# Tile 3's blocks and the first weight's low parts move to GpSimd; VectorE moves one more tile and loads its numbers one tile ahead

## The diff under test

GpSimd makes the blocks of tile 3, which VectorE made, and then, after the first weight's identity, the four low-part chunks of that weight. VectorE copies tile 14 from PSUM as well as 11 and 13, so ScalarE copies one tile less; ScalarE's first high chunk comes after tile 8 instead of 9. The row `meta` of a tile holds the adapter that starts at the next tile, and VectorE reads a whole row of four numbers with one load, one tile ahead, where it read single numbers just before their use. The first product waits for the first weight's low parts chunk by chunk, not for all four.

```diff
@@ -32,16 +32,16 @@
 
 
 LAST = NAT - 1
-TO_DVE = (11, 13)
+TO_DVE = (11, 13, 14)
 TO_ACT = tuple(n for n in range(LAST) if n not in TO_DVE)
 
 
-BY_POOL = (0, 1, 4, 6, 9, 11, 13)
+BY_POOL = (0, 1, 3, 4, 6, 9, 11, 13)
 BY_DVE = (0,) + tuple(n for n in range(NAT) if n not in BY_POOL)
-POOL_FIRST = 7
-
-
-HI_AFTER = {9: 1, 10: 3, 12: 4}
+POOL_FIRST = 8
+
+
+HI_AFTER = {8: 1, 10: 3, 12: 4}
 
 
 H_ALL = 0
@@ -58,7 +58,7 @@
 T_END = T_W1 + CONDS * CH
 
 
-M_START, M_PLACE, M_NEW, M_WIDTH = 0, 1, 2, 4
+M_START, M_PLACE, M_NEXT, M_WIDTH = 0, 1, 2, 4
 
 
 def build(nc, x, head, eye, tab, w0, out):
@@ -177,7 +177,7 @@
             return eng.value_load(totals[0:1, at:at + 1], min_val=least, max_val=largest)
 
         def new_place(eng, t):
-            return eng.value_load(meta[0:1, t, M_NEW:M_NEW + 1], min_val=0, max_val=ADAPTERS - 1)
+            return eng.value_load(meta[0:1, t - 1, M_NEXT:M_NEXT + 1], min_val=0, max_val=ADAPTERS - 1)
 
         def chunk(c):
             return slice(c * STEPS, (c + 1) * STEPS)
@@ -323,6 +323,10 @@
             pool.wait_ge(eye_added, CHUNKS)
             for n in BY_POOL[POOL_FIRST:]:
                 block(n)
+            for c in range(CHUNKS):
+                pool.wait_ge(w_hi_ready, c + 1)
+                nc.gpsimd.tensor_tensor(chunk_of(w_lo, 0, c), chunk_of(w_raw, 0, c),
+                                        chunk_of(w_hi, 0, c).bitcast(F32), ALU.subtract).then_inc(w_split, 1)
             pool.wait_ge(meta_ready, 1)
             pool.wait_ge(pool_block, len(BY_POOL))
             n_used = total(pool, 1, 1, ADAPTERS)
@@ -444,6 +448,7 @@
 
             v.memset(zeros[:], 0.0).then_inc(zeros_set, 1)
             v.memset(u_raw[:, :, ROWS:U_COLS], 0.0).then_inc(raw_end_zeroed, 1)
+            emptied = mark(v.memset(meta[:], 0))
 
             def block(n):
                 diagonal_of(n, v, ENG.DVE).then_inc(dve_block, 1)
@@ -510,20 +515,19 @@
                 v.tensor_tensor(chunk_of(w_lo, k, c), chunk_of(w_raw, k, c),
                                 chunk_of(w_hi, k, c).bitcast(F32), ALU.subtract).then_inc(w_split, 1)
 
-            def lo_first(c):
-                dve.wait_ge(w_hi_ready, c + 1)
-                chunk_lo(0, c)
-
-            def lo_of(t):
-
-                k = new_place(dve, t)
+            def row(t):
+
+                start, _, following, _ = fours(ENG.DVE, meta[:].rearrange("o t m -> o (t m)"), M_WIDTH * t, ROWS - CH)
+                return start, nc.s_assert_within(following, 0, ADAPTERS - 1)
+
+            def lo_of(k):
+
                 with dve.If(k > 0):
                     for c in range(CHUNKS):
                         dve.wait_ge(w_hi_ready, k * CHUNKS + (c + 1))
                         chunk_lo(k, c)
 
-            def split(t):
-                start = dve.value_load(meta[0:1, t, M_START:M_START + 1], min_val=0, max_val=ROWS - CH)
+            def split(t, start):
                 if t >= U_RING:
                     dve.wait_ge(z_ready, t - U_RING + 1)
                 raw = u_raw[:, :, bass.ds(start, P)]
@@ -537,6 +541,7 @@
 
             dve.wait_ge(rows_ready, 1)
             v.tensor_copy(used[:], rows_ps[0:1, 64:64 + ADAPTERS]).then_inc(used_ready, 1)
+            after(emptied)
             filled = mark(v.tensor_copy(meta[:, :, M_START:M_START + 2].rearrange("o t v -> o v t"),
                                         rows_ps[0:1, 0:2 * MAX_TILES].rearrange("o (v t) -> o v t", v=2)))
             spared = mark(v.scalar_tensor_tensor(spare[:], slots_ps[0:1, 0:ALL_SLOTS], 0.0,
@@ -547,20 +552,18 @@
             after(based)
             mark(v.scalar_tensor_tensor(out_row[:], spare[:], float(CH), bases[:], ALU.mult, ALU.add))
             after(rose)
-            final = mark(v.tensor_tensor(meta[:, 1:, M_NEW], meta[:, 1:, M_PLACE], risen[:, 1:], ALU.mult))
+            final = mark(v.tensor_tensor(meta[:, :MAX_TILES - 1, M_NEXT], meta[:, 1:, M_PLACE], risen[:, 1:], ALU.mult))
 
             after(final)
             v.memset(risen[:, 0:1], 0.0).then_inc(meta_ready, 1)
             for n in BY_DVE[2:]:
                 block(n)
-            out_of_psum(11)
-            lo_first(0)
-            lo_first(1)
-            out_of_psum(13)
-            lo_first(2)
-            lo_first(3)
-
-
+            for n in TO_DVE:
+                out_of_psum(n)
+
+
+            n_tiles = total(dve, 0, MIN_TILES, MAX_TILES)
+            (_, new), (start, following) = row(0), row(1)
             at = fours(ENG.DVE, pos_row, SLOTS * LAST, ROWS - CH)
             dve.wait_ge(u_ready, LAST + 1)
             for j in range(SLOTS):
@@ -576,25 +579,26 @@
             dve.wait_ge(u_hi_chunk, CHUNKS // 2)
             dve.wait_ge(u_hi_ready, 1)
             v.tensor_tensor(by_chunk(u_lo[:, 0, :]), raw, high.bitcast(F32), ALU.subtract).then_inc(u_split, 1)
-            lo_of(1)
-            n_tiles = total(dve, 0, MIN_TILES, MAX_TILES)
-
-            def step(t):
-                split(t + 1)
-                if t + 2 < MAX_TILES:
-                    lo_of(t + 2)
-
-            def step_from(t):
-                if t + 1 == MAX_TILES:
-                    return
-                with dve.If(n_tiles > t + 1):
-                    step(t)
-                    step_from(t + 1)
+
+            def step(t, now, later):
+
+                split(t, now)
+                if t + 1 < MAX_TILES:
+                    ahead = row(t + 1)
+                    lo_of(later)
+                    return ahead
+
+            def step_from(t, now, later):
+                with dve.If(n_tiles > t):
+                    ahead = step(t, now, later)
+                    if t + 1 < MAX_TILES:
+                        step_from(t + 1, *ahead)
                     dve.sem_inc(ended, 1)
 
-            for t in range(MIN_TILES - 1):
-                step(t)
-            step_from(MIN_TILES - 1)
+            lo_of(new)
+            for t in range(1, MIN_TILES):
+                start, following = step(t, start, following)
+            step_from(MIN_TILES, start, following)
             dve.sem_inc(ended, 1)
 
         @prog.tensor
@@ -643,7 +647,6 @@
 
                 if t == 0:
                     k = 0
-                    pe.wait_ge(w_split, CHUNKS)
                 else:
                     k = pe.value_load(meta[0:1, t, M_PLACE:M_PLACE + 1], min_val=0, max_val=ADAPTERS - 1)
                     pe.wait_ge(w_split, k * CHUNKS + CHUNKS)
@@ -654,10 +657,9 @@
                 u = t % U_RING
                 for c in range(CHUNKS):
                     of = slice(c * P, (c + 1) * P)
-                    if t == 0 and c < CHUNKS // 2:
-                        pe.wait_ge(u_hi_chunk, c + 1)
-                    if t == 0 and c == CHUNKS // 2:
-                        pe.wait_ge(u_hi_ready, 1)
+                    if t == 0:
+                        pe.wait_ge(u_hi_chunk, c + 1) if c < CHUNKS // 2 else pe.wait_ge(u_hi_ready, 1)
+                        pe.wait_ge(w_split, c + 1)
                     nc.tensor.matmul(z_ps[t % 2][:], u_hi[:, u, of], chunk_of(w_hi, k, c), start=(c == 0), stop=False)
                     nc.tensor.matmul(z_ps[t % 2][:], u_hi[:, u, of], chunk_of(w_lo, k, c), start=False, stop=False)
                 pe.wait_ge(u_split, t + 1)
```

## The program it belongs to

```
x = x + einsum('bsi,boi->bso', x, weight[itok_B_3_7])     # 512x512 weights, adapter 3..7 of 8
x = x + einsum('bct,bcd->bdt', x, weights[itok_B_0_15])   # 32x32 weights, 16 of them
```

## The kernel as it stood

| | |
|---|---|
| time, median of 3 runs | 82.11 us (81.96 to 82.31) |
| profiled execution: its time / its span | 82.31 us / 80.5 us |
| TensorE matmul busy | 69.9 us (87%) |
| VectorE busy | 48.5 us (60%) |
| ScalarE busy | 33.8 us (42%) |
| GpSimd busy | 20.7 us (26%) |
| VectorE idle before tile high parts (L530), "issue" | 10.8 us |
| TensorE idle before products (L661), for a weight's low part | 2.0 us in three waits |
| TensorE idle before mixes (L624), for VectorE's blocks | 2.2 us in two waits |
| granted TensorE clock, mean | 0.992 |

### Its profile

One profiled execution on the slowest core, in us unless ns is written; L12 is line 12 of the kernel. 1 busy time (PEld: TensorE's weight loads), 2 busy tenths in 40 slices (PEclk: granted clock), 3 DMA queues, 4 the chain that ended last, 5 costly groups with the idle time before them and its releaser, 6 DMA issues.

```text
span 80.5 us, 2134 instructions
## 1 busy us (share of the span) xinstructions
PE 69.9 (87%) x362; PEld 56.2 (70%) x362; DVE 48.5 (60%) x142; ACT 33.8 (42%) x102; POOL 20.7 (26%) x59
## 2 busy tenths in 40 slices
PE   3969759999969599789999999999999979999900
PEld 1228659999947288478888888888888748888600
DVE  3487768895996448956569655553936965550000
ACT  5103618899890492202087202228439220222020
POOL 6448873260096694029000000000000000000000
PEclk9999999999999999999999999999999999999996
DMA  0799999999999045993333443443244344135414
GB/s 0 180 367 314 376 394 373 376 404 408 411 401 360 24 106 132 273 331 87 84 78 98 104 104 92 100 118 83 71 105 122 76 108 114 46 89 143 124 25 119
DMA packets 7874, 14.74 MB, mean 183 GB/s; under 512 B 1648, under 2 KB 1840, under 8 KB 7856
## 3 DMA queue, kind: packets, MB, share of 16 engines
q1 hardware_dynamic: 7280, 13.12, 51.2%
q0 software_dynamic: 288, 1.05, 4.3%
q10 hardware_dynamic: 288, 0.39, 1.4%
HBM read 9.84 MB, written 4.72 MB: 181 GB/s over the span
## 4 chain that ended last, share of the span: by engine, by line
PE 59%; DVE 14%; issue 9%; DVEq 6%; ACTq 4%; ACT 2%
PE z_ps L661 15%; PE z_ps L662 15%; PE z_ps L666 15%; PE u_ps L624 10%; PE u_ps L606 3%; DVE w_lo L510 3%; ACT z_tile L383 2%; ACTq L387 2%; DVE blocks L200 2%; DVEq L526 2%; DVE u_raw L505 2%; DVE u_hi L530 1%; ACTq L180 1%; DVEq L180 1%; DVE u_lo L532 1%
## 5 line engine op out<-in xcount | busy, mean ns | idle before, releaser
L661 PE MATMUL z_ps<-w_hi,u_hi 128*128 (+1 forms) x72 | 28.5, 396 | 3.0 <-DVE w_lo L510 2.0
L662 PE MATMUL z_ps<-w_lo,u_hi 128*128 (+1 forms) x72 | 28.1, 390 | 0.0
L383 ACT COPY z_tile<-z_ps 128x512 f32<-128x512 f32 x18 | 10.5, 586 | 32.9 <-PE z_ps L666 32.9
L666 PE MATMUL z_ps<-w_hi,u_lo 128*128 (+1 forms) x72 | 19.3, 389 | 0.0
L661 PEld LDWEIGHTS z_ps<-w_hi,u_hi 128*128 128x128 f32 x72 | 13.5, 188 | 7.7 <-issue 3.6
L624 PE MATMUL u_ps<-blocks,x_all 128*128 128x128 f32 x122 | 14.5, 278 | 2.2 <-DVE blocks L200 2.2
L624 PEld LDWEIGHTS u_ps<-blocks,x_all 128*128 128x128 f32 x122 | 13.9, 192 | 2.9 <-issue 1.6
L530 DVE CAST u_hi<-u_raw 128x512 fp32r x17 | 7.7, 451 | 13.4 <-issue 10.8
L666 PEld LDWEIGHTS z_ps<-w_hi,u_lo 128*128 128x128 f32 x72 | 13.5, 188 | 2.8
L662 PEld LDWEIGHTS z_ps<-w_lo,u_hi 128*128 128x128 f32 x72 | 13.5, 188 | 2.6
L510 DVE TENSOR_TENSOR w_lo<-w_raw,w_hi (+1 forms) x20 | 12.9, 701 | 3.2 <-ACT w_hi L375 2.8
(11 more groups left out here) (68 smaller groups left out, 17.1 us busy)
## 6 DMA issues: line engine op xcount, KB each, us to landing
out<-z_tile SPq DMA_DIRECT2D x66, 64.0 KB, 1.6
x_all<-x SPq DMA_DIRECT2D x16, 256.0 KB, 5.3
w_raw<-w SPq DMA_DIRECT2D x6, 512.0 KB, 7.1
w_raw<-w SPq DMA_DIRECT2D x4, 256.0 KB, 5.5
w_raw<-w POOLq DMA_DIRECT2D x2, 512.0 KB, 4.7
out<-z_tile ACTq DMA_DIRECT2D x6, 64.0 KB, 1.9
tab_sb<-tab SPq DMA_DIRECT2D x1, 272.0 KB, 3.0
eye_sb<-eye SPq DMA_DIRECT2D x1, 64.0 KB, 4.8
```

The costliest lines, as they stand in the source:

```text
L383: nc.scalar.copy(z_tile[:, t % Z_RING, :], z_ps[t % 2][:]).then_inc(z_copied, 1)
L661: nc.tensor.matmul(z_ps[t % 2][:], u_hi[:, u, of], chunk_of(w_hi, k, c), start=(c == 0), stop=False)
L662: nc.tensor.matmul(z_ps[t % 2][:], u_hi[:, u, of], chunk_of(w_lo, k, c), start=False, stop=False)
L666: last = nc.tensor.matmul(z_ps[t % 2][:], u_lo[:, u, of], chunk_of(w_hi, k, c), start=False, stop=(c == CHUNKS - 1))
```

## A guess before measuring

TensorE was taken to bound the kernel, with 18 tile products at about 2.72 us each, so only its idle time could be won: 1.0 + 0.9 + 0.7 + 0.4 = 3.0, taken as 3.3 us, giving 78.8 us, from 77.6 to 80.6.

## Timing with the edit

Change in run time: -2.7%.

The changed kernel takes 79.88 us (79.77 to 79.99, 4 runs), the kernel before 82.03 us (81.93 to 82.31, 4 runs): a ratio of 0.9732, with a 95% interval of 0.9702 to 0.9761. It is 2.15 us faster. The profiled executions took 82.31 and 79.92 us, with spans of 80.5 and 78.2 us; in the profiled pair the difference is therefore 2.39 us, because the profiled execution of before lay above its median. Executions more than 1.5% longer than the shortest of the same kernel are left out of every ratio.

What follows compares the result with a forecast made beforehand.

Steps and rivals of the forecast that it cites:

- The mixes start up to 1.4 us earlier: TensorE before tile 3's mix: GpSimd has that tile's blocks at about 8 us, so its 1.41 us wait may go.
- 1.0 us of it reaches the end of the first product: End of the first product: of up to 1.4 us from earlier mixes, 1.0 us was counted as arriving.
- VectorE's added work ahead of its last copy out of PSUM: VectorE before its last copy: moving tile 14 and loading two rows of numbers cost perhaps 2 us.
- 0.9 us before tile 1's product: TensorE's 0.98 us wait for tile 1's high part, after 1.59 us of VectorE issue: loading ahead wins 0.9 us.
- 0.7 us before tile 3's product: TensorE's 0.75 us wait for the second weight's low part, behind VectorE's loads: 0.7 us won.
- 0.4 us before tile 14's product, for the same reason: TensorE's 0.57 us wait before tile 14, put down to VectorE's loads: 0.4 us won.
- Sum 3.0, rounded up to 3.3: Whole kernel: 1.0 + 0.9 + 0.7 + 0.4 = 3.0 us, taken as 3.3 us with some chance of more in the mixes.
- The extra 0.3 us for the mixes: The mixes: some chance of more gain there, lifting the sum from 3.0 to 3.3 us.
- GpSimd's low parts take 1.0 to 1.8 us each and end between 22 and 25 us, and hardly show: First weight's four 128x512 low parts on GpSimd, from 17.93 us; the product waits chunk by chunk, so they hardly show.
- the feared other side, 3 us a chunk: GpSimd's subtraction beside busy VectorE takes 3 us a chunk; first product ends at about 31 us; about 83.5 us; slower 0.06.

## Looking back

### Why the prediction was right in direction and too high in size

The main cause of the 2.15 us is that two small delays were taken off TensorE: tile 3's blocks no longer hold up the mixes, and VectorE's register loads no longer stand before the high and low parts of the products. The kernel before with these two parts alone ran at 0.9690 of its time (0.9651 to 0.9729), the whole change at 0.9732 (0.9702 to 0.9761), and the change with these two undone at 0.9974 (0.9947 to 1.0002). Taken back singly, the blocks cost about 0.8 us and the loads about 0.7 us, each give or take 0.5. In the traces TensorE's last low-part group starts 0.97 us later without the one, 0.93 us without the other and 2.25 us without both; the single losses add up to less than the whole, as each of the two by itself already brings part of what the other brings. The rest of the change wins nothing that the times show (0.9690 without it, 0.9732 with it, and the intervals overlap).

The prediction said 78.8 us, in a range of 77.6 to 80.6, and faster with a chance of 0.9; it was 79.88 us. Its terms, one by one:

- *The mixes start up to 1.4 us earlier.* Right: TensorE's wait of 1.41 us for tile 3's blocks went away, and the last mix started 1.56 us earlier.
- *1.0 us of it reaches the end of the first product.* Too high: it was 0.40 us (27.02 to 26.62). The prediction put VectorE's added work ahead of its last copy out of PSUM at perhaps 2 us, which is near: the copy stood 1.71 us in issue, and the first product then 1.27 us for the high part made from it. But it set against this that VectorE drops the first weight's low parts, and dropping them won nothing, as the last point says. With VectorE reading single numbers just before their use again, that copy started 1.46 us earlier and the first product ended 0.92 us earlier, at 25.70 us.
- *0.9 us before tile 1's product, as loading ahead takes VectorE's issue away.* The wait went, and by the distance of starts it was worth 1.15 us: from the first product's low-part group to tile 1's product it was 2.08 us before and 0.93 us after. The recorded wait of 0.98 us understates it, as matmul records overlap. But the loads were only moved ahead of VectorE's last copy, and the first product lost what this one gained: with the single loads back, tile 1's product started at 26.68 us, 0.22 us later than with the loads ahead. The two terms together were forecast at 1.9 and measured 1.55 us, and 1.33 us of that stay without the loads ahead; with tile 3's blocks put back as well, nothing does (28.00 us). So up to tile 1 nearly all of it came from the earlier mixes; the loads ahead paid later, 0.72 us by tile 3's product.
- *0.7 us before tile 3's product.* It was 0.35 us (1.90 less 1.55): a wait of 0.43 us stayed, for the tile's high part, which VectorE makes after the second weight's four low parts. Those took 3.30 us there and the high part 0.68 us, against 2.50 and 0.42 us in the kernel before; GpSimd's additions to the next weights ran beside them. With tile 3's blocks alone back on VectorE they began as long after tile 1's product (1.95 us, against 1.96), GpSimd was done earlier, they took 2.79 and 0.41 us, and tile 3's product did not wait.
- *0.4 us before tile 14's product, for the same reason.* It was 0.85 us (2.75 less 1.90). The recorded wait was 0.57 us, but by the distance of starts the kernel before lost 0.86 us there. How much of it is the loads' stays open: with the single loads put back TensorE lost 0.21 us, and with tile 3's blocks put back as well 0.60 us. The pause in VectorE's issue close ahead (before the last high part that precedes that weight's low parts) was 0.89 us in the first of these, 1.28 us in the second and 1.35 us in the kernel before, where 0.86 to 0.99 is common. The longer pause goes with the larger loss; what lengthens it was not tested.
- *Sum 3.0, rounded up to 3.3.* TensorE won 2.75 us. That this is near 3.0 is partly luck: the first product's term and tile 3's were 0.6 and 0.35 us too high, the other two 0.25 and 0.45 us too low. The extra 0.3 us for the mixes had no row behind it and did not come. And no term stood for the end: ScalarE, which copies and stores the last tiles, lost 0.3 us, as its copies of tiles 15 and 16 are 3.21 us apart instead of 2.90. So 2.44 us were left at the last copy, 2.39 us between the profiled executions and 2.15 us between the medians.
- *GpSimd's low parts take 1.0 to 1.8 us each and end between 22 and 25 us, and hardly show.* Right: 1.28 us each, the last at 23.05 us. What the prediction got wrong is that taking them from VectorE was worth something. With them alone back on VectorE the kernel ran at 0.9681 (0.9630 to 0.9731) of the kernel before, no slower than with them on GpSimd, since VectorE's subtractions ran while its queue loaded registers. No run shows the feared other side, 3 us a chunk.

The page "Perfetto Trace Analysis" of the Trainium skill (section "Per-engine timelines", on VectorE and ScalarE) says that the sequencer hands an instruction to a wait queue and is then free to fetch the next one. The trace agrees: in the kernel before with only the two parts added, where VectorE makes the low parts, register loads ran from 21.28 to 22.66 us beside two subtractions that ran from 21.11 to 22.39 us.

The 0.3 us in ScalarE's tail go with tile 14's move to VectorE and ScalarE's earlier first high chunk, which no run parted: in both timed kernels that left tile 14 with ScalarE the two copies are 2.90 us apart, in all six that moved it 3.20 to 3.22 us. The chain of waits puts it on a pause of 0.33 us between two register loads. What causes the pause was not tested.

### What to carry to other kernels

Price a register load as work of the queue, not of the engine: arithmetic that is already under way can run beside it, while a copy that stands behind the loads is late by most of their time (here 1.46 us of 1.71). Ask where "ahead" is: just before the last copy of a stage, loading ahead moved the wait from one product to the one before, and it paid only at the tiles behind. Price a wait by the distance of starts, not by the recorded idle time (1.15 against 0.98 us, 0.86 against 0.57). And when a stage starts earlier, look which engine hands over at its end, and read the tail of the program for a term of its own.

### What the runs showed of the hardware

VectorE and GpSimd slowed one another. VectorE's low part of a tile (128x512, two inputs from SBUF) took 0.69 us alone and 0.83 us beside GpSimd's additions, and four low parts of a weight took 3.30 us beside them and 2.50 us after they had ended; four of GpSimd's 128x128 additions took 1.72 us while VectorE was idle for most of it, 0.43 us each, and eight 6.42 us beside VectorE, 0.80 us each. Timeline of the changed kernel:

```profile
25.62 6.42 POOL L305 TENSOR_TENSOR w_raw<-w_raw,eye_sb 128x128 f32<-128x128 f32 x8 [0.87 <-DMA w_raw<-w]
...
27.31 0.83 DVE L536 TENSOR_TENSOR u_lo<-u_raw,u_hi 128x512 fp32r<-128x512 f32 x1
...
38.47 1.72 POOL L305 TENSOR_TENSOR w_raw<-w_raw,eye_sb 128x128 f32<-128x128 f32 x4 [5.25 <-DMA w_raw<-w]
...
59.13 2.50 DVE L515 TENSOR_TENSOR w_lo<-w_raw,w_hi  x4 [0.57 <-ACT w_hi L379]
```

The Trainium skill's page "SBUF — State Buffer" (section "Who interferes with whom") says that a VectorE instruction with two inputs from SBUF contends with a GpSimd one that reads SBUF, and calls the use of their shared pair of ports an exclusive lock. The trace agrees that both slow down, but not that one is held for the whole of the other: at 29.02, 29.90 and 30.77 us subtractions began in turn with additions, 0.87 us apart, less than the 0.63 and 0.43 us that the two take alone (2.50/4 and 1.72/4), together 1.06. That the slowing left tile 3's product its wait of 0.43 us is borne out by two traces: where only tile 3's blocks were back on VectorE, the four low parts took 0.51 us less, the high part behind them 0.27 us less, and the wait was gone. It was not run by itself.

While it had products to do, TensorE's clock fell in one of the eight profiled executions. In that of the kernel with the first weight's low parts alone back on VectorE the granted clock was 0.83 between 25 and 35 us, after waits of 0.36 and 0.98 us in the first product: matmuls then started 0.42 us apart (27.52 and 27.94 us) instead of 0.23, which is the lower of the two levels, 1.2 GHz. That execution took 80.61 us, the other three 79.38 to 79.83 us. The changed kernel waited 1.27 us at the same place and kept a clock of 1.00, so the wait alone does not explain it. The busy times of that stretch, by windows (us, then busy time of TensorE, its weight loads, VectorE, ScalarE and GpSimd, the granted clock, DMA share, GB/s):

```profile
25.00:35.00 10.00, 10.00 (x38) 8.10 (x37) 8.02 (x14) 3.95 (x7) 5.63 (x10) 0.83 0.49 158
```
